# A vision tower with routed experts: tokens routed in two batches, the first seven expert tiles run inside the last attention group

**Trace summary.** The page is one execution under the profiler, slowest core; times in us unless marked ns, Lnnn a source line. Parts: engine busy times, 40 slices in busy tenths (PEclk is TensorE's granted clock), DMA queues, the critical chain, the costliest instruction groups (busy, mean ns, idle before and its releaser), DMA issues.

```text
span 754.6 us, 16943 instructions
## 1 busy us (share of the span) xinstructions
PE 649.4 (86%) x6443; PEld 531.3 (70%) x6444; DVE 368.8 (49%) x892; ACT 245.9 (33%) x478; POOL 213.0 (28%) x344
## 2 busy tenths in 40 slices
PE   1698999999999999999999999954304999999995
PEld 1575776885885885886786886743204999999994
DVE  0325458368458458448547547635402434434341
ACT  0314145334335424425524534413011322323220
POOL 2242105105204203303213213302171233333332
PEclk9988999999999999999999999976656999999998
DMA  8772140140050050050042000099256111121210
GB/s 177 263 191 63 43 128 2 43 125 0 26 141 0 2 163 2 0 132 34 0 109 57 0 1 2 2 326 379 76 196 236 41 58 52 49 55 42 62 33 0
DMA packets 31194, 62.45 MB, mean 83 GB/s; under 512 B 2542, under 2 KB 19471, under 8 KB 29248
## 3 DMA queue, kind: packets, MB, share of 16 engines
q1 hardware_dynamic: 27184, 52.98, 23.6%
q0 software_dynamic: 3072, 7.54, 3.0%
q10 hardware_dynamic: 912, 1.57, 0.8%
HBM read 43.45 MB, written 19.55 MB: 83 GB/s over the span
## 4 chain that ended last, share of the span: by engine, by line
PE 76%; DVE 9%; issue 4%; DMA 3%; POOL 3%; ACT 3%; ACTq 0%; DVEq 0%; POOLq 0%; SPq 0%
PE proj L1109 25%; PE mix L1109 12%; PE score L1109 11%; PE proj L1173 6%; PE proj L1124 6%; PE turn L1222 4%; DVE max_f L648 3%; PE mix L1258 3%; PE mix L1240 2%; PE score L1191 2%; POOL slot_rows L579 2%; PE score L1208 2%; DVE fprobs L650 1%; PE turn L1135 1%; DVE sum_f L655 1%
## 5 line engine op out<-in xcount | busy, mean ns | idle before, releaser
L1109 PE MATMUL proj<-zT,qk_w 128*128 128x256 f32 x512 | 119.4, 388 | 1.4 <-ACT zT L939 1.4
L1109 PEld LDWEIGHTS proj<-zT,qk_w 128*128 128x128 f32 x512 | 96.8, 194 | 17.1 <-issue 2.0
L1109 PEld LDWEIGHTS score<-slot_inT,w_now 128*128 128x128 f32 x736 | 87.3, 195 | 5.4 <-issue 2.4
L1109 PE MATMUL score<-slot_inT,w_now 128*128 128x128 f32 x736 | 87.8, 278 | 3.7 <-issue 2.1
L1109 PE MATMUL mix<-expert_w,midT 128*128 x368 | 83.3, 379 | 0.8 <-DVE slot_out L908 0.8
L1109 PEld LDWEIGHTS mix<-expert_w,midT 128*128 128x128 f32 x368 | 68.1, 190 | 9.5 <-issue 1.1
L503 POOL TENSOR_TENSOR fprobs<-fprobs,rsum_f 128x512 f32<-128x512 f32 x32 | 32.7, 1044 | 142.0 <-DVE rsum_f L657 142.0
L1087 ACT ACTIVATE midT<-score,b_now 128x128 f32<-128x128 f32 x92 | 26.3, 369 | 122.1 <-PE score L1109 122.1
L1173 PE MATMUL proj<-v_w,zT 128*64 128x512 f32 x256 | 60.0, 601 | 2.9 <-DVE qkT L681 2.9
L1109 PE MATMUL proj<-out_w_sb,oT 128*128 128x256 f32 x256 | 59.6, 386 | 1.4 <-ACT h L939 0.6
L1109 PEld LDWEIGHTS proj<-out_w_sb,oT 128*128 128x128 f32 x256 | 47.7, 192 | 10.5 <-issue 4.0
(11 more groups left out here) (177 smaller groups left out, 1072.7 us busy)
## 6 DMA issues: line engine op xcount, KB each, us to landing
expert_w<-in_L_ffn_w SPq DMA_DIRECT2D x16, 1024.0 KB, 12.9
image_rows<-in_x SPq DMA_DIRECT2D x8, 768.0 KB, 5.2
slot_in<-slot_rows SPq DMA_DIRECT2D x23, 256.5 KB, 2.6
patches<-patch_rows SPq DMA_DIRECT2D x7, 768.0 KB, 4.3
features<-patches SPq DMA_DIRECT2D x14, 384.0 KB, 4.8
slot_rows<-empty_row SPq DMA_DIRECT2D x6, 769.5 KB, 7.5
qkv_raw<-in_L_attn_W_qkv SPq DMA_DIRECT2D x2, 1536.0 KB, 8.2
tok_w_sb<-in_L_tok_W SPq DMA_DIRECT2D x2, 768.0 KB, 11.4
```

The costliest lines, as they stand in the source:

```text
L1109: ins = pe.matmul(out_ap, lhsT, rhs, start=(n == 0), stop=(n == len(pairs) - 1))
```

**Old kernel.**

- time, median of 3 runs: 756.93 us (755.42 to 759.19)
- the profiled execution: 756.32 us, its span 754.6 us
- TensorE busy: 649.4 us (86%)
- VectorE, ScalarE, GpSimd busy: 368.8, 245.9, 213.0 us
- mean granted TensorE clock: 0.942
- device memory read, written: 43.45 MB, 19.55 MB

**Reference program.**

```python
h = tok(x, W)                                  # 2048 tokens x 256
h = h + attn(layernorm(h), W_qkv, W_out)       # 16 heads of 64, per image
u = layernorm(h)
# block on u:
hn = layernorm(u) * g1 + b1n
x2 = u + softmax(q k^T / 4) v @ wo + bo        # q, k, v from hn, 16 heads of 16
hn2 = layernorm(x2) * g2 + b2n
idx = argmax(hn2 @ gate_w + gate_b)            # expert of each token
mid = relu(hn2 @ w1[idx] + b1[idx])            # 256 -> 1024
moe = mid @ w2[idx] + b2[idx]                  # 1024 -> 256
return h + x2 + moe
```

**Change tried.**

- The first 14 tiles of tokens (groups 0 to 6) are routed as soon as "final" is through. Seven slot tiles of full 128 rows are made from them (EARLY = 7). The tokens that find no place there, and group 7, are routed after the last gate, into 16 slot tiles (LATE = 16).
- Normalised rows and residuals no longer stay on chip: each group stores them to device memory in the order of tokens. Rows are gathered by an indirect DMA per slot tile, into four buffers, instead of scattered first. Which token sits in which slot is found by a matrix product of one-hot tables.
- Weights are no longer resident: each slot tile loads its expert's 2 MB into one of seven buffers, the expert number read by the DMA queue. The copies of the up weights are gone.
- "last" is written out by hand: seven expert tiles stand between the steps of the last group's attention. The loop over slot tiles is unrolled.
- probsT has one half instead of two; the output rows have two buffers instead of one; the clearing of slots is gone.

```diff
+EARLY_TILES = TILES - GT // P
+EARLY = -((EXPERTS * (P - 1) - EARLY_TILES * P) // P)
+LATE = SLOT_TILES - EARLY
+W_BUFFERS = 7
+ROW_BUFFERS = 4
...
-        expert_w = sb("expert_w", [P, EXPERTS, KH * FFN + KF * HID], where=experts)
+        stream_w = sb("stream_w", [P, W_BUFFERS, KH * FFN + KF * HID])
...
     # the DMA queue (SyncE)
+            def store_kept(g):
+                sync.wait_ge(norm["2"]["out"], per_group(2, g, 2))
+                sync.wait_ge(residual_kept, per_group(2, g, 2))
+                sync.dma_start(kept_rows[bass.ds(g * GT, GT)].rearrange("(j p) h -> p j h", p=P), kept[:])\
+                    .then_inc(kept_stored, 16)
...
-            proj.wait_read(sync, Part("final"), "out1")
-            for e in range(EXPERTS - 2):
-                load_expert(e)
...
+            def load_weights(n):
+                if n == 0:
+                    proj.wait_read(sync, Part("final"), "out1")
+                if n >= W_BUFFERS:
+                    score.wait_full(sync, Part("last"), f"d{n - W_BUFFERS}")
+                e = sync.value_load(expert_of[0:1, n:n + 1], min_val=0, max_val=EXPERTS - 1)
+                buffer = n % W_BUFFERS
+                sync.dma_start(stream_w1[:, buffer], w1[bass.ds(e, 1)]...).then_inc(w_landed[buffer], 16)
+                sync.dma_start(stream_w2[:, buffer], w2[bass.ds(e, 1)]...).then_inc(w_landed[buffer], 16)
+            sync.wait_ge(experts_known, 1)
+            for n in range(EARLY):
+                load_weights(n)
+            store_kept(GROUPS - 1)
+            sync.wait_ge(experts_known, 2)
+            for n in range(EARLY, SLOT_TILES):
+                load_weights(n)
...
     # GpSimd
-            for t in range(TILES):
-                to_slots = bass.IndirectOffsetOnAxis(ap=slot_of[:, t:t + 1], axis=0)
-                pool.indirect_dma_start(out=slot_rows, out_offset=to_slots, in_=kept_all[:, t], in_offset=None)\
-                    .then_inc(scattered, 16)
...
+            def gather(n):
+                buffer = n % ROW_BUFFERS
+                if n == 0 or n == EARLY:
+                    pool.wait_ge(rows_known, 1 if n == 0 else 2)
+                    pool.wait_ge(kept_stored, 16 * (GROUPS if n == 0 else GROUPS + 1))
+                if n >= ROW_BUFFERS:
+                    turn.wait_full(pool, last, f"t{n - ROW_BUFFERS}")
+                    pool.wait_ge(slot_based, n - ROW_BUFFERS + 1)
+                rows = kept_rows[0:EARLY_TILES * P] if n < EARLY else kept_rows
+                pool.indirect_dma_start(out=slot_in[:, buffer], out_offset=None, in_=rows,
+                                        in_offset=bass.IndirectOffsetOnAxis(ap=row_of[:, n:n + 1], axis=0))\
+                    .then_inc(slot_in_landed[buffer], 16)
+            root("u", last.f)
+            root("1", last.f)
+            for n in range(ROW_BUFFERS):
+                gather(n)
+            pool.wait_ge(b2_landed, 16)
+            base(0)
+            for r in range(2):
+                scale_probs("f", of_strip(r), r, last.f)
...
     # VectorE
+            moments("u", last.f)
+            choose(Part("final"), EARLY_TILES)
+            normed("u", u, h2, last.f)
...
+            moments("1", last.f)
+            count("ranksA", EARLY_TILES)
+            normed("1", z1, u, last.f)
+            full_tiles()
+            experts_of(0, EARLY)
+            slots("ranksA", EARLY_TILES, EARLY, True)
+            place(EARLY_TILES, EARLY)
+            fqk1_out(last)
+            look_up("tableA", 0, EARLY)
+            for r in range(STRIPS):
+                minus_max("f", of_strip(r), r, last, strip_ring[r], f"fs{r}", last.f)
+            rows_in(0)
...
+            choose(last, TILES)
+            mid_half(4)
+            rows_in(5)
+            count("ranksB", TILES)
+            tiles_left()
+            experts_of(EARLY, LATE)
+            rows_out(3)
+            mid_half(5)
+            rows_in(6)
+            slots("ranksB", TILES, LATE, False)
+            rows_out(4)
+            place(TILES, LATE)
+            mid_half(6)
+            rows_out(5)
+            look_up("tableB", EARLY, LATE)
...
     # TensorE
+            ranks("ranksA", 1, EARLY_TILES)
+            turn_rows(last, "hnT", z1, norm["1"]["out"], last.f)
+            fqk(last)
+            table("tableA", 1, EARLY_TILES, EARLY)
+            fscores(last)
+            fvalues(last)
+            turn_in(0)
+            up(0)
+            turn_in(1)
+            up(1)
+            turn_probs(last, "f", 0, last.f)
+            turn_in(2)
+            down(0)
+            fmix_values(last, 0)
+            turn_probs(last, "f", 1, last.f)
+            up(2)
+            fmix_values(last, 1)
+            fout(last, 0)
+            turn_in(3)
+            down(1)
+            fout(last, 1)
+            up(3)
+            turn_rows(last, "z2T", z2, norm["2"]["out"], last.f)
+            turn_in(4)
+            down(2)
+            gate(last)
+            up(4)
+            ranks("ranksB", 2, TILES)
...
+            up(6)
+            down(5)
+            table("tableB", 2, TILES, LATE)
+            down(6)
+            turn_in(EARLY)
+            up(EARLY)
+            turn_in(EARLY + 1)
+            for n in range(EARLY, SLOT_TILES):
+                if n + 1 < SLOT_TILES:
+                    up(n + 1)
+                if n + 2 < SLOT_TILES:
+                    turn_in(n + 2)
+                down(n)
```

More of the change, by code:

```diff
@@ L61 @@
 class Part:
-    PHASES = {"start": "n", "first": "cn", "body": "cfn", "final": "cf", "last": "f"}
+    PHASES = {"start": "n", "first": "cn", "body": "cfn", "final": "cf", "last": "fm"}
     def __init__(self, kind, i=None):
@@ L76, with __init__ @@
 class Ring:
-    def __init__(self, nc, ctx, name, uses):
+    def __init__(self, nc, ctx, name, uses, last=None):
         self.banks = [ctx.enter_context(nc.psum_tensor(f"{name}{b}", [P, 512], F32)) for b in range(2)]
@@ L87, in __init__ @@
         self.uses = {kind: [u for u in uses if u[1] in phases] for kind, phases in Part.PHASES.items()}
-        assert all(len(u) % 2 == 0 for u in self.uses.values())
+        if last is not None:
+            self.uses["last"] = last
+        assert all(len(u) % 2 == 0 for kind, u in self.uses.items() if kind != "last")
     def _where(self, kind, step):
@@ L274, in vit_tower @@
[L274 to L278, removed]
+            soft[n] = tuple(sb(f"{what}_{n}", [P, GROUP, PAIRS]) for what in ("max", "sum", "rsum"))
+        b2_rows = sb("b2_rows", [P, EXPERTS * HID])
+        slot_in = sb("slot_in", [P, ROW_BUFFERS, KEPT])
@@ L283, in vit_tower @@
             ("fpT10", "f", 2), ("fpT11", "f", 2), ("pT00", "c", 1), ("pT01", "c", 1), ("pT10", "c", 1),
[1 row of a table removed]
[1 row of a table added]
+            last=[("hnT", "f", 1), ("t0", "m", 1), ("t1", "m", 1), ("fpT00", "f", 2), ("fpT01", "f", 2), ("t2", "m", 1),
+                  ("fpT10", "f", 2), ("fpT11", "f", 2), ("t3", "m", 1), ("z2T", "f", 1)]
+            + [(f"t{n}", "m", 1) for n in range(4, SLOT_TILES)])
         proj = Ring(nc, ctx, "proj", [
@@ L407, in next_group @@
                 load_features(sync, g)
+            sync.dma_start(b2_rows[:], b2.rearrange("e h -> (e h)").partition_broadcast(P)).then_inc(b2_landed, 16)
             next_group(1)
[L411 to L415, removed]
@@ L456, in _ @@
-            next_slot_tile(SLOT_TILES - 3, 0)
+            def store_kept(g):
[3 more added lines that the diff above has]
+                    .then_inc(kept_stored, 16)
+            sync.sem_inc(kept_stored, 16)
+            next_group(2)
+            with sync.Fori(0, GROUPS - 3) as g:
+                store_kept(g)
+                next_group(g + 3)
@@ new lines, in base @@
+            def base(n):
+                buffer = n % 2
+                rows = n % ROW_BUFFERS
+                e = pool.value_load(expert_of[0:1, n:n + 1], min_val=0, max_val=EXPERTS - 1)
+                pool.wait_ge(slot_in_landed[rows], 16 * (n // ROW_BUFFERS + 1))
+                if n >= 2:
+                    score.wait_read(pool, last, f"d{n - 2}")
+                pool.tensor_tensor(slot_base[:, buffer], slot_in[:, rows, HID:2 * HID], b2_rows[:, bass.ds(e * HID, HID)],
+                                   ALU.add).then_inc(slot_based, 1)
@@ new lines, in _ @@
+            root("1", last.f)
+            for n in range(ROW_BUFFERS):
+                gather(n)
+            pool.wait_ge(b2_landed, 16)
+            base(0)
+            for r in range(2):
+                scale_probs("f", of_strip(r), r, last.f)
+            bo_to_u(last)
+            for r in range(2, STRIPS):
+                scale_probs("f", of_strip(r), r, last.f)
+            gather(4)
+            base(1)
+            store(0)
+            gather(5)
+            base(2)
+            store(1)
@@ new lines, in _ @@
+            gather(6)
+            base(3)
+            root("2", last.f)
+            keep_residual(last)
+            for n in range(2, 6):
+                store(n)
```

(250 more changed lines are left out.)

517 lines of the change are left out of this document (217 added, 300 removed), and 4 rows, old and new, of tables (proj, turn).

**Predicted.** Bound: last group's serial attention, then routing and scatters, with TensorE little used for 84 us, then full. Rows and tiles to 600 us, 116 us of tiles, 10.5 us fill and drain, 2 and 3 us more: 732 us, range 721 to 746.

**Effect.** New time over old: 0.9585, so faster.

| | before | after |
|---|---|---|
| time, median | 757.21 us (4 runs) | 724.97 us (723.78 to 725.59, 4 runs) |
| ratio to before | | 0.9585, 95% interval 0.9568 to 0.9601 |
| span of the profiled execution | 754.6 us | 723.2 us |
| TensorE busy | 649.4 us (86%) | 662.5 us (92%) |
| ScalarE, GpSimd busy | 245.9, 213.0 us | 221.1, 197.7 us |

The account below looks back on a forecast made before the run.

Parts of the forecast that it names:

- Row numbers of the first batch at 513 us, tile 0 at 521 us, at a low clock: Last group's attention: first routing shares VectorE with the norms, giving row numbers about 513 us and tile 0 about 521 us.
- From there to 600 us: 51 us of tiles, 15 us of the group's own products, 8 us for both tables, 5 us of stalls, with the wait for rows: From tile 0 until the second batch's rows arrive: tiles, own products, tables and stalls between engines lead to 600 us.
- The groups before the last do not change: Earlier groups: no change expected, as stores of kept rows have a whole group's time.
- Sixteen tiles at 7.25 us and 10.5 us of fill and drain: After 600 us: sixteen expert tiles take 116 us, fill and drain 10.5 us, giving a span of 727 us.
- Span to time 2 us, and 3 us for slips: End of the sum: time stands 2 us above the 727 us span, with 3 us allowed for slips, giving 732 us.
- From the first scatter to the first product were 28.5 us, which the change removes: Before the first expert product: the change removes the scatters; first scatter to first expert product was 28.5 us.
- The weight stream does not bind but slows the gathers: Expert tiles: 2.1 MB weights take 5.5 us at 380 GB/s, under 7.25 us; seven buffers run ahead, but gathers slow.
- A gather should take about 4.5 us, the last scatter's 3.6 us and its issue: Row gather per slot tile: about 4.5 us, sized from the last scatter's 3.6 us and its issue.
- The strongest way to the slower side, a stream of 175 GB/s and so 12 us a tile: Late tiles: streaming beside gathers reaches only 175 GB/s; sixteen tiles from 572 us end near 770 us; slower had 0.03.

**Why the prediction was nearly right.**

**The main cause.** The kernel got faster because 51 us of expert work, seven tiles of 7.25 us, now run in the stretch between the last group's input and the first tile that needs all tokens routed, where TensorE was busy only 25.5 of 84 us. That stretch grew by 20.4 us, from 84.1 to 104.5 us, and not by 50.75 us: 30.3 us saved, of 31.4 us by the spans. Variants of the kernel split the gain. With a single routing batch and no early tile, but with gathers and streamed weights, the kernel took 750.66 us, ratio 0.9919 to before, 6.1 us less. With the seven tiles all behind the last gate, over the second routing, it took 734.46 us, ratio 0.9724, 14.8 us less again. Putting them between the attention steps gave the last 10.5 us. So gathers in place of scatters are about a fifth of the gain, and the tiles moved under waits the rest.

**The forecast size, 732 us.** Measured 724.97 us, within the 721 to 746 us given, 7 us below the middle value. By steps:

- *Row numbers of the first batch at 513 us, tile 0 at 521 us, at a low clock.* Measured 509.8 and 519.84 us; its up product took 5.47 us against 3.57 us at the full clock. Right; the row numbers came 3.2 us and the tile 1.2 us early.
- *From there to 600 us: 51 us of tiles, 15 us of the group's own products, 8 us for both tables, 5 us of stalls, with the wait for rows.* The terms of this step were mis-sized, though their sum was not far off: 75.9 us were measured instead of 79, to 595.75 us. Two terms were too large, since the group's query, key, value and score products and the first table had run before tile 0 and were counted again: what was left were about 8 us of own products and 4 us of table. One was too small: 14 up and down products took about 56.5 us in the chain, where 49 us were due at the full clock, and three of them were far off (5.47, 5.14 and about 6.6 us). The stalls were about right: TensorE was idle for 5.9 us from 520 to 596 us. The errors, 11 us too much and 7 us too little, nearly cancelled; that the sum came within 3.1 us is luck in part.
- *The groups before the last do not change.* Right: the last group's input was complete at 491.24 us, before at 490.88 us.
- *Sixteen tiles at 7.25 us and 10.5 us of fill and drain.* 116 + 10.5 = 126.5 us forecast, 127.4 us measured. Right within 1 us; fill and drain took 11.4 us, after 12.9 us in the kernel before.
- *Span to time 2 us, and 3 us for slips.* 1.8 us, and no slips.
- *From the first scatter to the first product were 28.5 us, which the change removes.* True as an entry, misleading as a saving: what replaces the scatters is nearly as long when nothing covers it. In the kernel with a single routing batch and no early tile the first product started only 5.5 us earlier than before, 569.5 against 575.0 us. The forecast was not hurt, as it summed the new timeline and did not subtract.
- *The weight stream does not bind but slows the gathers.* Right on both. TensorE never waited for weights. The first gather of the second batch took 6.44 us, and 4.0 us with the weight loads held back until it had landed. The Trainium skill (DMA: Bandwidth & Descriptors, Queues, rings and completion order) says that each DMA engine takes turns between the queues that have work; the two durations agree with that.
- *A gather should take about 4.5 us, the last scatter's 3.6 us and its issue.* From issue to landing it took 4.0 us alone and 6.4 us beside the stream. The 3.6 us already count from the start of the scatter's issue at 565.65 us, so that its 0.96 us were added twice, and the stream's part was named but not priced.
- *The strongest way to the slower side, a stream of 175 GB/s and so 12 us a tile.* Did not happen, and no row of the kernel before showed such a rate for loads: 380 GB/s beside the gathers, 5.5 us a tile, and no TensorE wait for weights.

**The low clock.** Tiles in the gap are worth less than at their steady price. The granted clock was 0.71 from 491 to 520 us, 0.80 from 580 to 590 us and 0.69 from 590 to 600 us. The Trainium skill (TensorE: Matmul & The Clock Gate, What's actually happening) says that the gate knows 1.2 and 2.4 GHz, that the lower one is the default and that activity releases it. Up products of 5.5 us beside steady ones of 3.57 us agree with products that run partly at 1.2 GHz. But not each fall followed an idle stretch: the one behind the second table came with TensorE busy all the time by the profile (the rows are in the last section). The kernel with all seven tiles behind the gate pays both: its first tile began at a granted clock of 0.50 and its up product took 5.53 us, and the up product behind its second table took 6.36 us.

What stays open: whether holding the weights back for the gather makes the kernel faster. Its ratio to before, 0.9556, and that of the change, 0.9585, have intervals that overlap.

**What to carry to other kernels.**

When a phase waits for information about all of its input, find the part that is known earlier and run it under the wait; what counts is not how long the wait is but what the engine with the most work does in it. Price the moved work in its new place, with the clock there and with the delay that it brings to the chain it is put into: here tiles between the steps held the last gate up by some 18 us and were still worth 10.5 us more than tiles behind it. Before taking a costly step's duration as a saving, time its replacement uncovered: 28.5 us of scatters and loads became 23 us of tables and gather, and only expert work run over them took them off the path.

**What the runs showed of the hardware.**

- The granted clock fell while TensorE was, by the profile, busy without a break. From 580 to 590 us it was 0.80 with TensorE busy 10.0 of 10 us. Before the fall TensorE had run the second table, 32 passes with an output of 16 columns each, and the down product behind it took 6.63 us instead of 3.46 us. The two in the changed kernel's timeline, and the stretches of the table and of the 3 us behind it:

```profile
582.95 4.07 PE L1254 MATMUL score<-r_codes,fprobs 128*128 128x16 f32 x32
...
586.86 6.63 PE L1254 MATMUL score<-stream_w,midT 128*128 128x256 f32 x16
```

```profile
583.00:587.00 4.00, 4.00 (x34) 4.00 (x32) 0.43 (x1) 0.00 (x0) 0.99 (x1) 0.87 1.04 391
587.00:590.00 3.00, 3.00 (x9) 2.37 (x9) 0.66 (x5) 0.00 (x0) 1.69 (x2) 0.50 1.10 374
```

  The kernel with the seven tiles behind the gate shows the same behind its second table, where an up product took 6.36 us instead of 3.57 us:

```profile
572.00:575.00 3.00, 3.00 (x15) 3.00 (x16) 0.66 (x5) 0.00 (x0) 0.52 (x1) 0.50 0.99 373
```

  In the kernel with one batch TensorE had been idle for 10.1 us before the table and the granted clock was 0.50 already; 7 us of table did not raise it:

```profile
552.00:560.00 8.00, 7.02 (x32) 6.90 (x32) 0.89 (x2) 0.00 (x0) 0.00 (x0) 0.50 1.07 377
```

  What in the table's products brings the fall was not tested.

- Loads of 2.1 MB per tile with an expert number read at run time kept 373 to 386 GB/s from 580 to 640 us, with indirect gathers of 2 KB rows and indirect stores beside them. The indirect stores of the output then took 6.0 us to land instead of 2.7 us, which no engine on the path waited for.
